# A power on GpSimd in place of ScalarE's logarithm and exponential in the normalizations outside the layers

## What was changed

The logarithm becomes an Identity that adds eps and writes to a new tile in SBUF, and the exponential becomes a tensor_tensor with the operation pow on GpSimd, whose second operand is a column that holds -0.5, broadcast. The normalizations inside the layers are untouched.

```diff
 def norm_parts(nc, k):
+    k.nvar = k.sb("nvar", [P, NORM_COLS])
-    k.N = k.sems("n_cen n_sq n_var n_log n_rstd n_link n_out")
+    k.N = k.sems("n_cen n_sq n_var n_floor n_rstd n_link n_out")
...
         for c, (at, n) in enumerate(chunks):
-
-            rstd = k.nrstd[:, at:at + n]
             act.wait_ge(N["n_var"], base + c + 1)
-            nc.scalar.activation(rstd, variance(c)[:, 0:n], ACT.Ln, bias=k.eps[:, 0:1]).then_inc(N["n_log"], 1)
-            act.wait_ge(N["n_log"], base + c + 1)
-            nc.scalar.activation(rstd, rstd, ACT.Exp, scale=-0.5).then_inc(N["n_rstd"], 1)
+            nc.scalar.activation(k.nvar[:, at:at + n], variance(c)[:, 0:n], ACT.Identity,
+                                 bias=k.eps[:, 0:1]).then_inc(N["n_floor"], 1)
+
+    def gpsimd(pool):
+        for c, (at, n) in enumerate(chunks):
+            pool.wait_ge(N["n_floor"], base + c + 1)
+            nc.gpsimd.tensor_tensor(k.nrstd[:, at:at + n], k.nvar[:, at:at + n], k.eps[:, 4:5].broadcast_to([P, n]),
+                                    ALU.pow).then_inc(N["n_rstd"], 1)
...
-    return {"tensor": tensor, "scalar": scalar, "vector": vector}
+    return {"tensor": tensor, "scalar": scalar, "vector": vector, "gpsimd": gpsimd}
...
-        k.eps = k.sb("eps", [P, 4])
+        k.eps = k.sb("eps", [P, 5])
...
-"eps": np.tile(np.array([EPS, 2, -TINY, TINY], f), (P, 1))
+"eps": np.tile(np.array([EPS, 2, -TINY, TINY, -0.5], f), (P, 1))
```

More of the change, by code:

```diff
@@ L1575, in constants @@
         "ident": np.eye(P, dtype=f), "centre": (np.eye(P) - 1.0 / P).astype(f),
-        "mean": np.full((P, P), 1.0 / P, f), "eps": np.tile(np.array([EPS, 2, -TINY, TINY], f), (P, 1)), "ident_bf": bf16(np.eye(P)),
+        "mean": np.full((P, P), 1.0 / P, f), "eps": np.tile(np.array([EPS, 2, -TINY, TINY, -0.5], f), (P, 1)), "ident_bf": bf16(np.eye(P)),
         "pick": bf16(pick.reshape(96, 2 * N_ST, P)), "spread": bf16(spread.reshape(96, 2, P)), "pick8": bf16(pick8),
```

## The program it belongs to

```python
def _layernorm(x, axis=-1, eps=1e-05):
    m = jnp.mean(x, axis=axis, keepdims=True)
    v = jnp.var(x, axis=axis, keepdims=True)
    return (x - m) / jnp.sqrt(v + eps)

x = L0_attn_u                                                  # (4, 1024, 128)
x = x + _layernorm(_L0_attn_ref(_layernorm(x), ...))           # selective scan
x = x + _layernorm(_L0_ffn_ref(_layernorm(x), ...))            # mixture of 8 experts
x = x + _layernorm(_L1_attn_ref(_layernorm(x), ...))           # 31-tap convolution
x = x + _layernorm(_L1_ffn_ref(_layernorm(x), ...))            # six layers: local attention and FFN
```

## Baseline

| | |
|---|---|
| time, median of 3 runs | 843.32 us (842.28 to 843.88) |
| profiled execution, its own time | 841.35 us |
| its span, slowest core (of 8: 829.6 to 839.2) | 839.2 us |
| busy: PE / DVE / ACT / POOL | 742.5 / 587.1 / 626.4 / 440.7 us |
| chain that ended last: PE / DVE / issue / POOL / ACT | 72 / 10 / 7 / 6 / 5% |

### Its profile

One profiled execution on the slowest core, in us unless ns is written; L12 is line 12 of the kernel. 1 busy time (PEld: TensorE's weight loads), 2 busy tenths in 40 slices (PEclk: granted clock), 3 DMA queues, 4 the chain that ended last, 5 costly groups with the idle time before them and its releaser, 6 DMA issues.

```text
span 839.2 us, 16114 instructions; the slowest of 8 cores (829.6 to 839.2 us)
## 1 busy us (share of the span) xinstructions
PE 742.5 (88%) x5727; PEld 527.2 (63%) x5728; DVE 587.1 (70%) x1011; ACT 626.4 (75%) x1184; POOL 440.7 (53%) x274
## 2 busy tenths in 40 slices
PE   6266699995596879999999999999999999999985
PEld 2133466652463357777777777777777777777864
DVE  1699521116684977888888888888888888888442
ACT  4667474544534569888998898998898998989863
POOL 0877102121575776666655667555766566665310
PEclk9589789999599899999999999999999999999997
DMA  8920000000000001100030003001300010000000
GB/s 223 302 83 0 0 1 1 0 1 0 0 2 0 0 2 53 57 2 1 28 108 2 2 28 109 2 1 29 107 2 2 1 29 1 2 2 2 1 2 16
DMA packets 9489, 25.19 MB, mean 30 GB/s; under 512 B 2860, under 2 KB 5452, under 8 KB 8292
## 3 DMA queue, kind: packets, MB, share of 16 engines
q1 hardware_dynamic: 9412, 24.18, 9.0%
HBM read 23.85 MB, written 0.33 MB: 29 GB/s over the span
## 4 chain that ended last, share of the span: by engine, by line
PE 72%; DVE 10%; issue 7%; POOL 6%; ACT 5%; DMA 0%; SPq 0%; DVEq 0%; POOLq 0%; ACTq 0%
PE banks L1260 12%; PE banks L1030 12%; PE banks L1175 7%; PE banks L1241 7%; PE banks L1125 6%; PE banks L1321 5%; PE banks L481 4%; PE banks L467 4%; DVE h L376 3%; PE banks L1226 3%; PE banks L1352 2%; PE banks L129 2%; POOL conv_acc L801 2%; PE banks L851 1%; POOL qk_rot L1090 1%
## 5 line engine op out<-in xcount | busy, mean ns | idle before, releaser
L1210 POOL TENSOR_TENSOR prob<-prob,row_inv 128x1024 f32<-128x1024 f32 x30 | 57.1, 1903 | 169.9 <-DVE row_inv L1205 169.9
L1083 POOL TENSOR_TENSOR qk_rot<-qk_rot,rot_b 128x1024 f32<-128x1024 f32 x60 | 142.1, 2368 | 4.1 <-DVE rot_b L1077 4.1
L1030 PE MATMUL banks<-w_qk,x_a 128*128 128x512 f32 x240 | 124.1, 620 | 6.2 <-DVE x_b L1413 3.1
L1090 POOL TENSOR_TENSOR qk_rot<-qk_rot,rnorm 128x1024 f32<-128x1024 f32 x60 | 114.2, 1904 | 28.5 <-ACT rnorm L1054 28.5
L1260 PE MATMUL banks<-y_t,w_vo 128*128 128x128 f32 x960 | 128.1, 278 | 0.5 <-ACT y_t L971 0.5
L1260 PEld LDWEIGHTS banks<-y_t,w_vo 128*128 128x128 f32 x960 | 118.0, 192 | 15.5 <-issue 13.1
L1076 DVE TENSOR_TENSOR qk_rot<-banks,rot 128x512 f32<-128x512 f32 x120 | 83.0, 691 | 25.5 <-ACT qk_sq L1036 22.3
L1036 ACT ACTIVATE qk_sq<-banks 128x512 f32<-128x512 f32 x120 | 71.6, 597 | 27.5 <-PE banks L1030 24.0
L1077 DVE TENSOR_TENSOR rot_b<-banks,rot 128x512 f32<-128x512 f32 x120 | 81.7, 681 | 0.0
L1326 ACT ACT_TABLE_LOAD x60 | 77.0, 1283 | 1.1
L1125 PE MATMUL banks<-ident,qk_rot 128*128 128x128 f32 x480 | 73.7, 278 | 4.1 <-issue 2.1
(11 more groups left out here) (186 smaller groups left out, 1447.6 us busy)
## 6 DMA issues: line engine op xcount, KB each, us to landing
w_qk<-in_w_qk SPq DMA_DIRECT2D x6, 1024.0 KB, 8.5
wv_t<-in_wv_t SPq DMA_DIRECT2D x6, 512.0 KB, 3.6
w_o<-in_w_o SPq DMA_DIRECT2D x6, 512.0 KB, 4.5
w_up<-in_w_up SPq DMA_DIRECT2D x1, 2048.0 KB
w_dn<-in_w_dn SPq DMA_DIRECT2D x1, 2048.0 KB
w<-in_w SPq DMA_DIRECT2D x6, 341.0 KB, 3.0
w<-in_w SPq DMA_DIRECT2D x6, 192.0 KB, 3.0
pick<-in_pick SPq DMA_DIRECT2D x1, 768.0 KB, 7.2
```

What stands on the lines that cost most here:

```text
L1030: nc.tensor.matmul(bank[j % 2][:, :], x_a[:, blk(n)], w_qk[:, layer % 2, j * BANK:(j + 1) * BANK], start=True, stop=True).then_inc(S["proj ...
L1083: nc.gpsimd.tensor_tensor(both, both, rot_b[:, side * INNER:(side + 1) * INNER], ALU.add).then_inc(S["rope%d" % side], 1)
L1090: nc.gpsimd.tensor_tensor(heads, heads, rnorm[:, u, side * HEADS:(side + 1) * HEADS].unsqueeze(2).broadcast_to([P, HEADS, DH]), ALU.mult). ...
```

## A guess before measuring

The passes were taken as a strict serial chain. Powers on GpSimd add 55 to 83 us, ScalarE's replaced work takes off about 21 us: +35 to +60 us on 842 us, forecast 895 us, range 847 to 1070.

## Measured

Run time went up by 104.1%.

The changed kernel takes 1713.21 us (median of 4 runs, lowest 1712.93). One of the 4 runs of each kernel was slower by several per cent (1764.62 and 920.73 us), and the ratio is that of the other runs: 2.041 times as long (95% interval 2.031 to 2.051; the two medians alone give 2.03). Against the 843.32 us before it is 870 us more. The forecast was 895 us, with 847 to 1070 as its range.

The account below looks back on a forecast made before the run.

Parts of the forecast that it names:

- Where the pass is bounded: Normalization passes outside the layers: a strict chain with GpSimd idle, so the reciprocal root's time is paid nearly in full.
- What goes away: ScalarE in the passes: exponential removed, 0.42 us per 256 columns; logarithm becomes equally long Identity; about 21 us off, no table load.
- The handover and the place: Step moved to GpSimd at an add's price, 0.73 us per 256 columns: about 0.3 us latency in each of 8 passes, 2 to 3 us.
- GpSimd taken as idle in every pass: Passes outside the layers: GpSimd was said to be idle in a pass.
- The price of the power: GpSimd's software power: ten to twenty steps, 10 to 15 ns per column, 55 to 83 us over 5,504 columns; tail 30 to 40 ns.
- Back to back over a pair: Three pairs of passes: GpSimd runs its powers back to back over 1,280 columns in each.

## Looking back

### Why the direction was right and the size far too small

The main cause of the outcome is the price of GpSimd's power: 159.4 ns per column, 41.1 us for a 256-column chunk, 884.1 us in all, on a chain where nothing overlaps it. With that one operation turned into a product, over the same tiles and with the same waits, the kernel took 845.1 us instead of 1713.2 us.

- **Where the pass is bounded: right.** The prediction said that the passes are a strict chain and that whatever the reciprocal root takes is paid nearly in full. In the pair behind the experts the powers take 205.8 us of the stretch's 212.0 us after the change, and the stretches of passes grew by 870.8 of the 871.7 us of the spans.
- **What goes away: right in kind, too large in size.** The exponential, 0.42 us per 256 columns, is gone, and the Identity took 476 ns where the logarithm took 466. As forecast, no table load went: both kernels have 68. But the prediction took off about 21 us for ScalarE's logarithms and exponentials, as 6.5 us per pair of passes. Those 6.5 us run from the first logarithm to the last exponential and hold 1.9 us in which TensorE centres and averages for the second pass, which stays; and 3 x 6.5 + 2 x 2 is 23.5. All logarithms and exponentials of the kernel before take 19.6 us together. The kernel grew by 870 us with 884.1 us of powers, so some 14 us came off.
- **The handover and the place: the right order of size, by luck.** The prediction had 2 to 3 us for moving the step to GpSimd at the price of an add, as 0.3 us of latency in each of 8 passes. With a product there the kernel was 0.55% slower (0.22 to 0.87%), about 4.6 us. But the handover is 0.07 us, the product ran faster than the add that was taken as floor (612 against 726 ns), and pairs at full clock took 8.7 to 8.8 us as before.
- **GpSimd taken as idle in every pass: missed.** In the pair before the layers it clears two tiles, 3.8 us that ran beside the pass. With GpSimd's new step ahead of them in its program order they came 3.1 us behind the end of the pass, and the layers took 561.6 to 561.8 us where seven of eight cores had 558.5 to 558.8. With the product it was 560.9 to 563.0. By the traces this is the larger part of what the move itself costs; no run moved the two instructions out of the way.
- **The price of the power: this is the step that failed.** The prediction put it at 10 to 15 ns per column, as ten to twenty register steps at a third of an add's price (its factors give 7.5 to 15), and called 30 to 40 ns the tail. It measured 159.4 ns per column, over ten times the estimate and four times the tail. 5,504 columns times 159.4 ns are 877 us, where 55 to 83 us were written down, and the range fell with it. The form of the sum was right. Its one large term had no row behind it, since the trace held no power, and the width of the range should have said so: a guessed count of steps times a guessed price per step was treated as if it were known to a factor of three.
- **Back to back over a pair: slightly off.** GpSimd idles 2.9 us between the two passes of a pair, because TensorE centres all chunks before it averages the first. The prediction had the powers of a pair joined. With three pairs that is under 9 us.
- **TensorE's clock: left out, and small.** During a pair, with TensorE busy for 7.9 of 212 us, the granted clock is 0.51 to 0.52, close to the lower of its two levels (1.2 of 2.4 GHz), where it was 0.83 to 1.00 before. The convolution behind its pair, at 0.77 instead of 0.83, took 2.6 us more. The Trainium skill, "TensorE: Matmul & The Clock Gate", section "Part 1: The HAM clock gate", says that TensorE's clock is 1.2 GHz when it is idle. The trace agrees.

What the 159.4 ns are made of was narrowed down. A power over a single partition took 41,116 ns for 256 columns, one over 16 took 41,108 and one over 128 took 41,120. So a column costs the same however few of its partitions are asked for, and the power isn't worked off partition by partition over those alone that are asked for. The Trainium skill, "GPSIMD Engine Reference", section "Performance versus the Vector engine", describes eight cores with 16-wide SIMD, 128 values at a time. These three rows fit that, but they would also fit a core that goes through its 16 lanes in turn whether they are asked for or not, at about 10 ns each (159.4 / 16, an estimate that takes the 16 from that page). An exponent of -1 cost the same to 1 ns. Why a column takes as long as it does, whether by the number of its instructions or by something else inside the routine, no run here shows.

### What to carry to other kernels

An operation of GpSimd that no trace has yet shown is to be measured by itself, on one chunk, before it goes onto a serial path: the same instruction ran 67 times as long with a power as with a product (41,120 against 612 ns). At this price a power over many columns belongs on no critical path. Its cost goes by columns, however few partitions they hold, so a variance that stands alike in every partition, as here, pays a whole column for one value. Before a step moves to an engine that seems idle, look at what that engine's program has behind it: here 3.8 us of clearing, hidden until then, came to stand before the layers. When the forecast rests on one term without a row, its range has to span an order of magnitude or more.

### What the runs showed of the hardware

- GpSimd's power in float32 takes 159.4 ns per column plus about 0.3 us (41,120 ns for 256 columns). It is the same for 1, 16 and 128 partitions (41,116, 41,108 and 41,120 ns), and for exponents -0.5 and -1 (41,120 and 41,121 ns).
- The first power of the run took no longer than the second: the two of 512 columns took 163.81 us together and neither over 81.92 us. The first began 0.17 us after ScalarE's Identity had ended, so no loading of code shows in front of it there.
- GpSimd's product with a broadcast column took 612 ns for 256 columns and 1,038 ns for 512. Its add of two full tiles took 726 ns for 256.
